# Attention written out unit by unit, with TensorE reading keys, queries and values in place

## The edit

The hardware loops of the attention are gone: every unit, tile and exponential is written out, with constants in all waits. TensorE takes keys, queries and values straight from the stacks (kst, qst, vres, vlast), so the rings, qbuf and VectorE's copies into them are dropped. The value weights are 128x9 (eight columns and the ones that give the sum) where they were 128x32; O is set to zero once. The count of exponentials runs on over all units, and the PSUM and probability slots with it. TensorE waits once, ahead of the first unit, for the queries, the values and the last tile's values; for the second part of the first keys it waits at tile 24. The slots of the prologue's parts that lay in kring and qbuf get memory of their own. The repeat of the attention that is skipped for these inputs is written out too.

```diff
-CHUNK = 3
-CHUNKS = (NT + CHUNK - 1) // CHUNK
-STEP = 2 * CHUNK
-STEPS = NT // STEP
 TAKE = 2
 BANKS = GH * (NT - 1) + 1
 EXPS = (BANKS + TAKE - 1) // TAKE
-CHUNK_EXPS = GH * CHUNK // TAKE
 S_BANKS, P_BANKS = 6, 12
+S_SLOTS, P_SLOTS = S_BANKS // TAKE, P_BANKS // TAKE
 UNITS = 2 * GROUPS
-SB, EB, PB, OB, LB = 8, 3, 4, 2, 2
+LAG = 2
+SUMS_AT = 7
...
-        kring = sb("kring", [P, 2, 2, CHUNK * P], BF16)
-        vring = sb("vring", [P, 2, CHUNK, GH, 32])
-        qbuf = sb("qbuf", [P, 2, 2, HALF], BF16)
...
+        parts = sb("parts", [P, 4, 3, BANK], BF16)
+        part_slots = [parts[:, i, :, :] for i in range(4)]
...
-                    sp.wait_ge(o_copied, OB + 2 * (g - 1))
+                    sp.wait_ge(scores_ready, 2 * (g - 1) * EXPS)
...
+        def last_tile(e):
+            return min((TAKE * (e + 1)) // GH, NT) if e < EXPS - 1 else NT
+        def last_covered(e):
+            return min((min(TAKE * (e + 1), BANKS) - 1) // GH, NT - 1) + 1
         def attention_pe(pe, base):
-            def score(half, b):
-                t, j, c = b // GH, b % GH, b // GH // CHUNK
-                if t == NT - 1:
-                    for j in range(GH):
+            u0 = UNITS * base
+            def scores(u, e):
+                g, half, n = u // 2, u % 2, (u0 + u) * EXPS + e
+                if n >= S_SLOTS:
+                    pe.wait_ge(exp_done, n - S_SLOTS + 1)
+                if e == 0 and half == 0:
+                    pe.wait_ge(k_stack_in, 16 * K_LOADS if u0 + u == 0 else stacks_in(2 * GROUPS * base + g))
+                first, end = TAKE * e, min(TAKE * (e + 1), BANKS)
+                for b in range(first, end):
+                    t, j, bank = b // GH, b % GH, (TAKE * n + b - first) % S_BANKS
+                    if u0 + u == 0 and b == GH * K_CUTS[1] // P:
+                        pe.wait_ge(k_stack_in, stacks_in(0))
+                    if t < NT - 1:
                         r = slice(64 * (j % 2), 64 * (j % 2) + ROWS)
-                        last = nc.tensor.matmul(S[32 * j:32 * j + 32, b % S_BANKS, :],
-                                                kring[r, c % 2, j // 2, (t % CHUNK) * P:(t % CHUNK) * P + 32],
-                                                qbuf[r, half, j // 2, :], start=True, stop=True,
-                                                tile_position=(64 * (j % 2), 32 * j))
-                    return last
-                r = slice(64 * (j % 2), 64 * (j % 2) + ROWS)
-                return nc.tensor.matmul(S[:, b % S_BANKS, :], kring[r, c % 2, j // 2, (t % CHUNK) * P:(t % CHUNK + 1) * P],
-                                        qbuf[r, half, j // 2, :], start=True, stop=True)
-            def scores(half, e, u, step=0):
-                first, end = TAKE * e, min(TAKE * (e + 1), BANKS)
-                def room(e):
-                    pe.wait_ge(exp_done, u * EXPS + (e - S_BANKS // TAKE + 1 + EB) + step * 2 * CHUNK_EXPS)
-                if e < EXPS - 1:
-                    room(e)
-                for b in range(first, end):
-                    if e == EXPS - 2 and b == end - 1:
-                        room(e + 1)
-                    if b % (GH * CHUNK) == 0:
-                        pe.wait_ge(k_ready, u * CHUNKS + (b // (GH * CHUNK) + 1) + step * 2)
-                    last = score(half, b)
+                        last = nc.tensor.matmul(S[:, bank, :], kst[r, 2 * (g % 2) + j // 2, t * P:(t + 1) * P],
+                                                qst[r, 2 * g + j // 2, half * HALF:(half + 1) * HALF], start=True, stop=True)
+                    else:
+                        for j in range(GH):
+                            r = slice(64 * (j % 2), 64 * (j % 2) + ROWS)
+                            last = nc.tensor.matmul(S[32 * j:32 * j + 32, bank, :],
+                                                    kst[r, 2 * (g % 2) + j // 2, t * P:t * P + 32],
+                                                    qst[r, 2 * g + j // 2, half * HALF:(half + 1) * HALF], start=True, stop=True,
+                                                    tile_position=(64 * (j % 2), 32 * j))
                 last.then_inc(scores_ready, 1)
-            def values(half, t, u, step=0, start=False):
-                c = t // CHUNK
-                if t % CHUNK == 0:
-                    pe.wait_ge(v_ready, u * CHUNKS + (c + 1) + step * 2)
-                pe.wait_ge(exp_done, u * EXPS + (min(GH * t + GH, BANKS) - 1) // TAKE + (1 + EB) + step * 2 * CHUNK_EXPS)
-                b = GH * t + half * (P_BANKS // 2)
+            def values(u, t):
+                g, half = u // 2, u % 2
+                if t == 0 and u >= 2:
+                    pe.wait_ge(linv_done, u0 + u - 1)
+                bank = TAKE * (u0 + u) * EXPS + GH * t
                 for j in range(GH):
                     if t == NT - 1:
-                        v, bank = vlast_now[:, 32 * j:32 * j + 32], b % P_BANKS
+                        v, b = vlast[:, g, 32 * j:32 * j + D + 1], bank
                     else:
-                        v, bank = vring[:, c % 2, t % CHUNK, j, :], (b + j) % P_BANKS
-                    last = nc.tensor.matmul(O[32 * j:32 * j + 32, half, :], v, probs[:, bank, :],
-                                            start=start, stop=(t == NT - 1), tile_position=(0, 32 * j))
+                        v, b = vres[:, t, GH * g + j, :], bank + j
+                    last = nc.tensor.matmul(O[32 * j:32 * j + D + 1, half, :], v, probs[:, b % P_BANKS, :],
+                                            start=(t == 0), stop=(t == NT - 1), tile_position=(0, 32 * j))
                 last.then_inc(probs_used, 1)
-            def tile(half, t, u, step=0, start=False):
-                scores(half, 2 * t + 2, u, step)
-                if 2 * t + 3 < EXPS:
-                    scores(half, 2 * t + 3, u, step)
-                values(half, t, u, step, start)
-            def spread_sums(half, u):
-                pe.wait_ge(o_copied, u + (1 + OB))
-                nc.tensor.matmul(O[:, half, :], selL[:, :], Uraw[:, half, :], start=True, stop=True).then_inc(l_ready, 1)
-            def group(g, last_group):
-                for half in range(2):
-                    u = g * 2 + (UNITS * base + half)
-                    pe.wait_ge(linv_done, u + (LB - 1))
-                    for t in range(STEP):
-                        tile(half, t, u, start=(t == 0))
-                    spread_sums(1 - half, u - 1)
-                    with pe.Fori(1, STEPS) as i:
-                        for t in range(STEP):
-                            tile(half, t, u, i)
-                    for t in range(STEPS * STEP, NT - 1):
-                        tile(half, t, u)
-                    if not (last_group and half == 1):
-                        pe.wait_ge(q_ready, u + 2)
-                        scores(1 - half, 0, u + 1)
-                        scores(1 - half, 1, u + 1)
-                    values(half, NT - 1, u)
-            pe.wait_ge(q_ready, UNITS * base + 1)
-            scores(0, 0, UNITS * base)
-            scores(0, 1, UNITS * base)
-            with pe.Fori(0, GROUPS - 1) as g:
-                group(g, False)
-            group(GROUPS - 1, True)
-            spread_sums(1, UNITS * base + UNITS - 1)
-            pe.wait_ge(normed, UNITS * base + UNITS - 1)
+            def completed(u, e):
+                if e < 0:
+                    u, e = u - 1, e + EXPS
+                if u >= 0:
+                    for t in range(last_tile(e - 1) if e else 0, last_tile(e)):
+                        pe.wait_ge(exp_done, (u0 + u) * EXPS + e + 1)
+                        values(u, t)
+            def spread_sums(u):
+                pe.wait_ge(o_copied, u0 + u + 1)
+                nc.tensor.matmul(O[:, u % 2, :], selL[:, :], Uraw[:, u % 2, :], start=True, stop=True).then_inc(l_ready, 1)
+            pe.wait_ge(o_zero, 1 + base)
+            for u in range(UNITS):
+                for e in range(EXPS):
+                    scores(u, e)
+                    completed(u, e - LAG)
+                    if e == SUMS_AT and u:
+                        spread_sums(u - 1)
+            for e in range(EXPS - LAG, EXPS):
+                completed(UNITS - 1, e)
+            spread_sums(UNITS - 1)
+            pe.wait_ge(normed, u0 + UNITS - 1)
...
+            pe.wait_ge(pool_step, 8)
+            pe.wait_ge(values_done, CT // STAGE)
+            pe.wait_ge(last_values_in, 16 * GH)
+            pe.wait_ge(q_stack_in, 16 * (2 * SLOTS + 2))
             attention_pe(pe, 0)
...
-            def exps(half, e, u, step=0, first_step=False):
-                first, end = TAKE * e, min(TAKE * (e + 1), BANKS)
-                if first_step and end <= P_BANKS:
-                    tile = min((end + BANKS - P_BANKS) // GH, NT - 1) - NT
-                else:
-                    tile = (end - 1 - P_BANKS) // GH
-                act.wait_ge(probs_used, u * NT + (tile + 1 + PB) + step * STEP)
```

(164 more changed lines are left out.)

## The program it belongs to

```python
def _L0_xattn_ref(x, context, w_qkv, w_proj, b_proj):
    qkv = (x @ w_qkv.T).reshape(B, N, 3, H, D).transpose(2, 0, 3, 1, 4)
    q, k, v = (qkv[0], qkv[1], qkv[2])
    kv = context.reshape(B, N_c, 2, H, D).transpose(2, 0, 3, 1, 4)
    extra_k, extra_v = (kv[0], kv[1])
    k = jnp.concatenate([extra_k, k], axis=2)
    v = jnp.concatenate([extra_v, v], axis=2)
    attn = jnp.einsum('bhnd,bhmd->bhnm', q * scale, k).astype(jnp.float32)
    attn = jax.nn.softmax(attn, axis=-1).astype(dtype)
    out = jnp.einsum('bhnm,bhmd->bhnd', attn, v)
    out = out.transpose(0, 2, 1, 3).reshape(B, N, C)
    return out @ w_proj.T + b_proj
...
x = x + jnp.tanh(g_xattn[0]) * _L0_xattn_ref(_layernorm(x, axis=-1), ctx_2048, ...)
x = x + jnp.tanh(g_ffn[0]) * _L0_ffn_ref(_layernorm(x, axis=-1), ...)
```

## Baseline

| what | value |
|---|---|
| median of three runs | 1064.9 us |
| the profiled execution's own time | 1069.82 us |
| its span | 1067.7 us |
| ScalarE busy | 913.3 us (86%) |
| of it the exponentials (L833), 936 of them | 857.5 us, from 92.1 us on, the last one starting at 971.3 us |
| TensorE busy | 865.7 us (81%) |
| of it value matmuls (L613), score matmuls (L577) | 497.4 us, 285.7 us |
| VectorE busy | 222.3 us (21%) |
| of it copies into the rings (L947) | 98.4 us |
| instruction queues (DMA) | 25 packets, 0.31 MB |

### Profiler output for the unedited kernel

How to read it: one execution, slowest core, us unless ns; L and a number is a source line. 1 busy time by engine, 2 the same in 40 slices (tenths; PEclk the granted TensorE clock), 3 DMA queues, 4 the chain that set the end, 5 groups by cost and what they waited for, 6 DMA issues and landing times.

```text
span 1067.7 us, 18153 instructions
## 1 busy us (share of the span) xinstructions
PE 865.7 (81%) x6197; PEld 206.8 (19%) x6197; DVE 222.3 (21%) x560; ACT 913.3 (86%) x1057; POOL 71.2 (7%) x71
## 2 busy tenths in 40 slices
PE   2516788888888888888888888888888888887867
PEld 2302111111111111111111111111111111113556
DVE  5451111111121112111211121112111221113525
ACT  2634799999999999999999999999999999994124
POOL 4550000000000000000000000000000000000135
PEclk8657899999999999999999999999999999999589
DMA  6953550000004400000033000000000000001530
GB/s 179 274 175 70 112 79 1 1 1 0 0 0 58 50 0 0 0 0 0 0 55 54 0 0 0 0 0 0 1 1 0 0 1 0 0 0 29 159 113 15
DMA packets 35449, 38.09 MB, mean 36 GB/s; under 512 B 2838, under 2 KB 32057, under 8 KB 34656
## 3 DMA queue, kind: packets, MB, share of 16 engines
q1 hardware_dynamic: 34560, 36.21, 15.0%
q0 software_dynamic: 864, 1.59, 0.4%
HBM read 27.47 MB, written 10.77 MB: 36 GB/s over the span
## 4 chain that ended last, share of the span: by engine, by line
ACT 41%; issue 34%; PE 11%; DMA 5%; ACTq 4%; DVE 3%; POOL 2%; SPq 0%; POOLq 0%; DVEq 0%
ACT work L833 40%; PE O L613 3%; ACTq L831 2%; DMA kst<-k_parts 2%; DMA k_parts<-parts 2%; PE S L798 2%; PE S L577 1%; PE S L807 1%; ACTq L830 1%; PE O L627 1%; ACTq L841 1%; DVE xn L942 1%; PE O L669 1%; POOL slot_rows L554 1%; DVE work L1067 1%
## 5 line engine op out<-in xcount | busy, mean ns | idle before, releaser
L833 ACT ACTIVATE work<-S 128x1024 f32<-128x1024 f32 x936 | 857.5, 1213 | 43.9 <-PE S L577 43.8
L613 PE MATMUL O<-work,vring 128*32 128x512 f32 x3712 | 497.4, 608 | 102.1 <-ACT work L833 100.6
L577 PE MATMUL S<-qbuf,kring 51*128 51x512 bf16 x1856 | 285.7, 383 | 12.6 <-DVE kring L947 10.0
L613 PEld LDWEIGHTS O<-work,vring 128*32 128x32 f32 x3712 | 73.5, 108 | 328.1 <-ACT work L833 314.2
L577 PEld LDWEIGHTS S<-qbuf,kring 51*128 51x128 bf16 x1856 | 53.7, 94 | 406.8 <-ACT work L833 264.1
L947 DVE TENSOR_SCALAR vring<-vres 128x108 f32 (+2 forms) x160 | 42.1, 263 | 416.6 <-PE O L613 416.6
L947 DVE TENSOR_SCALAR kring<-kst 128x768 bf16 (+2 forms) x160 | 56.3, 352 | 310.4 <-PE S L577 291.7
L539 POOL PARTITION_ALL_REDUCE lall<-lneg x1 | 0.4, 380 | 901.5 <-DVE lneg L1084 901.5
L922 ACT ACTIVATE kst<-S,b_now 128x128 f32<-128x128 f32 x60 | 17.2, 369 | 36.9 <-PE S L798 36.9
L984 DVE RECIPROCAL rest<-O 128x512 f32<-128x512 f32 x8 | 26.8, 3348 | 0.0
L558 POOL DMA_INDIRECT out_dram<-vres x15 | 19.7, 1314 | 24.0 <-DVE vres L1213 18.4
(11 more groups left out here) (153 smaller groups left out, 292.8 us busy)
## 6 DMA issues: line engine op xcount, KB each, us to landing
kst<-k_parts SPq DMA_DIRECT2D x36, 236.0 KB
work<-in_ctx_dram SPq DMA_DIRECT2D x10, 640.0 KB, 6.6
kst<-in_L_ffn_w_dram SPq DMA_DIRECT2D x16, 256.0 KB, 4.5
k_parts<-parts SPq DMA_DIRECT2D x6, 384.0 KB, 6.3
slot_rows<-blank SPq DMA_DIRECT2D x15, 129.0 KB, 3.4
vres<-slot_rows SPq DMA_DIRECT2D x5, 387.0 KB, 6.3
kst<-k_parts SPq DMA_DIRECT2D x12, 140.0 KB
k_parts<-kring SPq DMA_DIRECT2D x4, 384.0 KB, 6.0
```

The source lines that it names most:

```text
L577: return nc.tensor.matmul(S[:, b % S_BANKS, :], kring[r, c % 2, j // 2, (t % CHUNK) * P:(t % CHUNK + 1) * P], qbuf[r, half, j // 2, :], st ...
L613: last = nc.tensor.matmul(O[32 * j:32 * j + 32, half, :], v, probs[:, bank, :], start=start, stop=(t == NT - 1), tile_position=(0, 32 * j))
L833: nc.scalar.activation(probs[:, p0:p0 + end - first, :], S[:, first % S_BANKS:first % S_BANKS + end - first, :], ACT.Exp).then_inc(exp_don ...
```

## Measured

Slower: a run takes 0.57% more time than it did.

The changed kernel takes 1070.92 us (median of 13 runs, 1066.72 to 1074.08), the kernel before 1064.9 us (median of 13 runs, 1059.22 to 1069.26). The ratio is 1.0057, with a 95% interval from 1.0034 to 1.008: slower by about 6 us. The profiled execution of the changed kernel took 1074.08 us, and its span is 1072.2 us (1067.7 us before).

A forecast was written before the change was run, and what follows sets the result against it. ScalarE's exponentials were taken to bound the attention. Late exponentials at the start (+11.0 us), less 1.5 us of recovered idle time and 2 us at the borders, gave +7.5 us: 1072 us, range 1062 to 1086 us.

The forecast's parts named there:

- The bound: Inside a unit, ScalarE's back-to-back exponentials limit attention, about 0.917 us each; dropping copies and narrowing value weights brings almost nothing.
- The landing: At the start, the last tile's values, issued at 91.59 us behind the keys' second part, arrive at about 111 us.
- The size of the start: Before attention, twelve early exponentials run late, costing 11.0 us; 1.5 us returns from ScalarE's 2.90 us idle at 116.43 us.
- The borders: Between units, where ScalarE idles 0.90 us, 0.3 us comes back at each of seven, 2 us in all.
- Spreading the sums: Between units, TensorE's work that leaves ScalarE idle 0.71 us stays where it was and costs the same.
- Fetching written-out code: Where key loads fill the DMA queues, fetching instructions while running could add some us; the range was widened upward.
- The sum: Whole kernel: 11.0 - 1.5 - 2 = +7.5 us, giving 1072 us.
- The other side: At the start, values land soon after 93 us, attention runs through tile 23, gaining some 10 us: 1055 us; faster: 0.09.

## Afterwards

### Why the prediction was right, and where it missed

The main cause: the changed kernel lets TensorE wait, ahead of the first tile, for the values of the last key tile, which are needed 58 tiles later. Their 2 KB stood in the DMA queue behind twelve key loads and landed near 108.7 us, so attention began at 109.57 us instead of about 92 us. Of these 17.5 us only some were lost, as the kernel before ran twelve exponentials and then stood until its keys had landed: at 116.4 us the changed kernel was eight exponentials behind, 7.3 us. With that wait moved to the tile that reads the values, and nothing else changed, the kernel took 1054.94 us; with the wait kept and the small transfer issued ahead of the keys, 1054.21 us; and the kernel before with this wait added took 1077.8 us against 1066.2 us.

- **The bound.** The prediction took ScalarE's exponentials as the bound, with VectorE's copies and the width of the value weights off the path. That held: their busy time is 857.5 us before and 857.1 us after, a tile takes 1.84 us, and VectorE's busy time fell from 222.3 to 123.1 us without any effect on it.
- **The landing.** It put the last tile's values behind the second part of the keys, at about 111 us. It was about 108.7 us: right in kind, 2 us early in this run, 0.75 us of which is that the transfer was issued earlier (90.84 against 91.59 us). In the Trainium skill, page "DMA: Bandwidth & Descriptors", section "Queues, rings and completion order", descriptors on each DMA engine are consumed in ring order. By that rule a small transfer waits for the large ones in front of it on the same DMA engine; the traces agree, with 18 us behind twelve key loads and at most 5.5 us ahead of them.
- **The size of the start.** The prediction had 11.0 us for twelve exponentials done late, less 1.5 us: 9.5 us. Compared at the same exponential, the changed kernel is eight exponentials behind at 116.4 us, 7.3 us. The term was too large by 2.2 us, since attention began at 109.57 us and not 111.5 us as the sum implied.
- **The borders.** It gave 2 us back, 0.3 us at each of seven. They gave 0.45 us each, 3.2 us in all, mainly because the idle time of ScalarE at a border fell from 0.90 to 0.28 us. Spreading the sums cost the same as before, as forecast (0.71 and 0.75 us).
- **Fetching written-out code.** The prediction widened its range upward for it. Nothing came of it inside the attention: the instruction queues moved 1.04 MB instead of 0.31 MB, and from 600 to 700 us ScalarE was busy for 98.86 us, against 98.39 us with the loops. The Trainium skill, page "Runtime: NRT & Kernel Launch", section "Instruction fetch mechanics", says that each sequencer fetches its next block through its own DMA queue while it executes, mostly hidden. The trace agrees that it is hidden, with the busy times just given; no run here shows which queue serves which sequencer.
- **The sum.** 1072 us was forecast and 1070.92 us measured, a rise of 6.0 us where 7.5 was forecast; in the two profiled executions the spans differ by 4.5 us, made of 7.3 at the start, about 3.5 back until the last exponential (3.2 of it at the borders), and 0.7 in the part behind. Two terms were mis-sized, the start by 2.2 us and the borders by 1.2 us, both in the same direction. The medians lie closer to the forecast than the spans; with the kernel before ranging over 10 us in 13 runs, that closeness is partly luck.
- **The other side.** The way to a faster kernel that it named, the values landing past the keys at 93 us and attention running on, with 1055 us, did not happen by itself. With the small transfer issued ahead of the keys it was made to happen, at 1054.21 us.

The ranges of the times go with the same cause. With the wait moved, four runs lie within 2.9 us (1053.38 to 1056.25), while 13 runs of the kernel before lie within 10 us and 13 of the changed kernel within 7.4 us. But a range grows with the number of runs, and four are few. Among the small sets, the two kernels in which no landing behind the key loads holds attention have ranges of 2.9 us (the wait moved) and 3.8 us (the small transfer first), four runs each; the two in which one does have 5.1 us (the stop at tile 6 put back, five runs) and 5.6 us (the wait added to the kernel before, four runs). The landing itself moves: the thirteenth exponential, the first behind the stop at tile 6, starts at 111.60 us in the kernel before and at 106.56 us in the written-out kernel with that stop. That this makes the whole spread is an inference; no run isolated it.

### What to carry to other kernels

When loops are written out, the waits that sat inside them are easily gathered at the front; put each one at the first instruction that reads its data, and check when that data lands in the trace, not when it is issued. A transfer of a few KB that something early depends on belongs ahead of the large ones in its queue. Here one line in the wrong place cost 16 us and turned a rewrite worth about 1% (1054.94 against 1066.2 us) into one that loses 0.6%.

### What the runs showed that was not expected

- The change also moved a stop. The prediction put a gain of some 10 us on attention running on without it; the stop alone is less than half of that. The kernel before waited at tile 6 for keys of tile 24 and up; that the wait is now at tile 24 is hidden in the changed kernel by the later start. In the written-out kernel with the wait for the last values moved, the stop at tile 6 makes 1059.22 us and the stop at tile 24 makes 1054.94 us: 4.3 us, with the keys landing early (105.7 us) in the profiled execution with the stop. The whole gain over the kernel before is 11.3 us (1066.2 - 1054.94). The borders give 3.2 us, which leaves 4 us or so. Two things at the start can make them. No sums are spread in the first unit, so that behind the stop at tile 6 the fifteenth exponential follows the thirteenth by 2.79 us in the written-out kernel, where it took 4.83 us. And the part ahead of the attention may be shorter, as the last pieces of the queries are issued at 82.98 to 84.53 us in the four written-out executions and at 84.85 and 85.28 us in the two with loops. No run separates these.
- TensorE starts anew slowly after an idle stretch. In the changed kernel it stood from 89 to 108.8 us; from 109 to 116 us the granted clock was 0.53, near the level of 1.2 GHz, and from 118 to 125 us it was 1.00, the level of 2.4 GHz. Eight value matmuls took 1.89 us and four score matmuls 1.04 us in the first stretch, 1.05 and 0.60 us in the second, and ScalarE idled 0.69 and 0.42 us beside it. With the start at 89.89 us it was 0.69 and 0.92 us, in the kernel before 0.73 and 0.90 us. So a start costs ScalarE 1 to 1.6 us wherever it lies; the kernel before, which stops for the keys, runs at the low clock twice (0.50 granted from 111 to 116 us).
- The skipped repeat of the attention is jumped over before the output projection. The stretch named "issue" in the chain there took 4.83 and 4.71 us in two kernels with loops, and 5.17, 4.45, 5.45 and 6.42 us in four written out. The two groups overlap, so for TensorE a cost of the longer jump is not shown, but it is a part that differs by up to 2 us from one profiled run to another. For ScalarE the groups lie apart. It makes the same jump once VectorE has written the flag; from the end of that write to ScalarE's next instruction it took 1.27 us in both kernels with loops and 3.91, 4.04, 3.49 and 5.14 us in the four written out. ScalarE is not on the path there, so this cost no time, and no run changed the length of the jump alone.
